# A graph network block on one core: row loads, statistics and first messages in another order ahead of the gathers

## The edit

The node rows are loaded in four issues with three semaphores instead of two issues with one. The batch-norm vectors (bnv) are loaded right behind them with a semaphore of their own, ahead of the other constants. VectorE's batch-norm scales and the whole layer norm stand ahead of the pass count. Transposes, copies, relus and message products go quarter by quarter (four tiles, 512 columns), with the product of a quarter behind the transposes of the next. The transposes use banks 0 to 3 of ps and the products banks 4 to 7.

```diff
-            sp.wait_ge(S["s_zero"], 2)
-            ld(ROW[:, 0:NT - 1, :], A["x"][0:(NT - 1) * P, :].rearrange("(t p) d -> p t d", p=P), "s_x")
-            ld(ROW[0:LAST, NT - 1, :], A["x"][(NT - 1) * P:N, :], "s_x")
+            sp.wait_ge(S["s_zero"], 1)
+            for c, (a, b) in enumerate(((0, 4), (4, 8), (8, NT - 1))):
+                ld(ROW[:, a:b, :], A["x"][a * P:b * P, :].rearrange("(t p) d -> p t d", p=P), f"s_x{c}")
+            ld(ROW[0:LAST, NT - 1, :], A["x"][(NT - 1) * P:N, :], "s_x2")
+            ld(bnv.rearrange("p v c -> p (v c)"), A["bnv"], "s_bnl")
             ld(ident, A["ident"], "s_const")
             ld(iota8, A["iota8"], "s_const")
-            ld(bnv.rearrange("p v c -> p (v c)"), A["bnv"], "s_const")
+            sp.wait_ge(S["s_zero"], 2)
...
# ScalarE
             rows_and_std(0)
-            cols_out(0)
-
-            act.wait_ge(col[0], 8)
             act.wait_ge(S["s_bn"], 1)
-            for k in range(2):
-                act.activation(LT[:, k, :], YT[:, k, :], ACT.Relu, bias=bnb[:, k:k + 1],
-                               scale=bns[:, k:k + 1]).then_inc(S["s_lt"], 1)
+
+            def message(c):
+
+                act.wait_ge(S["s_msg"], c + 1)
+                act.activation(MT[:, 512 * c:512 * c + 512], ps[0:H, 4 + c, :], ACT.Relu, bias=bnb[0:H, 2:3],
+                               scale=bns[0:H, 2:3]).then_inc(S["s_mt"], 1)
+
             for c in range(4):
-                act.wait_ge(S["s_msg"], c + 1)
-                act.activation(MT[:, 512 * c:512 * c + 512], ps[0:H, c, :], ACT.Relu, bias=bnb[0:H, 2:3],
-                               scale=bns[0:H, 2:3]).then_inc(S["s_mt"], 1)
+                for k in range(2):
+                    act.wait_ge(colT[0], 2 * c + k + 1)
+                    act.activation(YT[:, k, 512 * c:512 * c + 512], ps[:, 2 * c % 4 + k, :], ACT.Copy).then_inc(col[0], 1)
+                for k in range(2):
+                    act.wait_ge(col[0], 2 * c + k + 1)
+                    act.activation(LT[:, k, 512 * c:512 * c + 512], YT[:, k, 512 * c:512 * c + 512], ACT.Relu,
+                                   bias=bnb[:, k:k + 1], scale=bns[:, k:k + 1]).then_inc(S["s_lt"], 1)
+                if c:
+                    message(c - 1)
+            message(3)
...
# TensorE
-            to_cols(0)
-            for c in range(4):
-                pe.wait_ge(S["s_lt"], 2)
+            def message(c):
+
+                pe.wait_ge(S["s_lt"], 2 * c + 2)
                 for k in range(2):
-                    mm = pe.matmul(ps[0:H, c, :], w1g[:, k, :], LT[:, k, 512 * c:512 * c + 512],
+                    mm = pe.matmul(ps[0:H, 4 + c, :], w1g[:, k, :], LT[:, k, 512 * c:512 * c + 512],
                                    start=(k == 0), stop=(k == 1))
                 mm.then_inc(S["s_msg"], 1)
+
+            for c in range(4):
+                for k in range(2):
+                    pe.wait_ge(lny[0], 4 * c + 4)
+                    if c >= 2:
+                        pe.wait_ge(col[0], 2 * c + k - 3)
+                    for t in range(4):
+                        tr = pe.transpose(ps[:, 2 * c % 4 + k, t * P:(t + 1) * P], YROW[:, 4 * c + t, k * P:(k + 1) * P],
+                                          ident)
+                    tr.then_inc(colT[0], 1)
+                if c:
+                    message(c - 1)
+            pe.wait_ge(S["s_npass"], 1)
+            message(3)
...
# VectorE, in layer_norm(0)
+                    elif t in (0, 4, 8):
+                        dve.wait_ge(S[f"s_x{t // 4}"], 16 * NLOAD[f"s_x{t // 4}"])
...
# VectorE, ahead of the edge loop
-            dve.wait_ge(S["s_span"], 2)
-            link(dve.tensor_reduce(span[0:1, 1:2], ps[0:1, 7, 0:125], AX.X, ALU.max))
-            link(dve.tensor_copy(npassI[0:1, 1:2], span[0:1, 1:2]))
-            link(dve.tensor_scalar(npassI[0:1, 1:2], npassI[0:1, 1:2], 3, None, ALU.arith_shift_right))
-            dve.tensor_scalar(npassI[0:1, 0:1], npassI[0:1, 1:2], 1, None, ALU.add).then_inc(S["s_npass"], 1)
-
-            dve.wait_ge(S["s_const"], 16 * NLOAD["s_const"])
+            dve.wait_ge(S["s_bnl"], 16)
             dve.tensor_scalar(bnt, bnv[:, 3, :], EPS, None, ALU.add).then_inc(S["s_bnvar"], 1)
...
-            dve.wait_ge(S["s_x"], 32)
             layer_norm(0)
+            dve.wait_ge(S["s_span"], 2)
+            link(dve.tensor_reduce(span[0:1, 1:2], ps[0:1, 7, 0:125], AX.X, ALU.max))
+            link(dve.tensor_copy(npassI[0:1, 1:2], span[0:1, 1:2]))
+            link(dve.tensor_scalar(npassI[0:1, 1:2], npassI[0:1, 1:2], 3, None, ALU.arith_shift_right))
+            dve.tensor_scalar(npassI[0:1, 0:1], npassI[0:1, 1:2], 1, None, ALU.add).then_inc(S["s_npass"], 1)
```

More of the change, by code:

```diff
@@ L271, in build @@
         S = {n: sem(n) for n in (
-            "s_zero", "s_idx", "s_const", "s_x", "s_w0", "s_lod", "s_lo", "s_npass", "s_dve", "s_span",
+            "s_zero", "s_idx", "s_bnl", "s_const", "s_x0", "s_x1", "s_x2", "s_w0", "s_lod", "s_lo", "s_npass", "s_dve", "s_span",
             "s_bnvar", "s_bnstd", "s_bn", "s_lt", "s_msg", "s_mt", "s_mtr", "s_mrow", "s_mtab",
@@ L283, in build @@
             "s_wb", "s_wbe", "s_wct", "s_wcol", "s_hh", "s_he", "s_yy", "s_out", "s_store", "s_base1")}
-        lnr = [[sem(f"{w}{n}") for n in range(4)] for w in ("rowT", "row", "lnvar", "lnstd", "lny", "colT", "col", "xt")]
+        lnr = [[sem(f"{w}{n}") if n or w not in ("rowT", "row", "xt") else None for n in range(4)]
+               for w in ("rowT", "row", "lnvar", "lnstd", "lny", "colT", "col", "xt")]
         rowT, row, lnvar, lnstd, lny, colT, col, xtd = lnr
@@ L716, in _ @@
                     n = 8 * i + t
-                    tr = pe.transpose(ps[:, 4 + i, t * H:(t + 1) * H], MT[:, n * P:(n + 1) * P], ident[0:H, 0:H])
+                    tr = pe.transpose(ps[:, i, t * H:(t + 1) * H], MT[:, n * P:(n + 1) * P], ident[0:H, 0:H])
                 tr.then_inc(S["s_mtr"], 1)
@@ L1157, in _ @@
                 dve.tensor_copy(MROW[:, 8 * i:8 * i + 8, :].rearrange("p t h -> p (t h)"),
-                                ps[:, 4 + i, :]).then_inc(S["s_mrow"], 1)
+                                ps[:, i, :]).then_inc(S["s_mrow"], 1)
             def centre(w, g, c):
```

## The program it belongs to

```python
xn = _layernorm(x, axis=-1)                    # x: 2000 x 256
# _L0_gnn_ref, H = 64, 64000 edges
xn = _bn(x, g_in, be_in, m_in, v_in)
layer_input = jax.nn.relu(xn)
msg = layer_input[node_in] @ w1 + b1
msg = jax.nn.relu(_bn(msg, g_msg, be_msg, m_msg, v_msg))
kern = jax.nn.relu(edge_input @ kw1 + kb1) @ kw2 + kb2
kern = kern.reshape(-1, H + 1, H)
msg = jnp.einsum('ejk,ek->ej', kern[:, 1:, :], msg) + kern[:, 0, :]
update = jax.ops.segment_sum(msg * edge_weight[:, None], node_out, num_segments=N)
...
# then two more layer norms, a linear layer, a second edge network,
# linear attention and a top-k feed-forward layer
```

## The kernel as it stood

| what | value |
|---|---|
| measured time, median of 3 runs | 1863.68 us (1863.09 to 1864.45) |
| profiled execution, its span | 2285.7 us |
| PE busy | 1697.3 us (74%) |
| DVE busy | 951.6 us (42%) |
| ACT busy | 654.0 us (29%) |
| POOL busy | 956.8 us (42%) |
| mean granted TensorE clock | 0.776 |
| clock in 0 to 20, 20 to 40, 40 to 60, 60 to 80 us | 1.00, 0.87, 0.76, 0.50 |

### Profiler output for the unedited kernel

The page is one execution under the profiler, slowest core; times in us unless marked ns, Lnnn a source line. Parts: engine busy times, 40 slices in busy tenths (PEclk is TensorE's granted clock), DMA queues, the critical chain, the costliest instruction groups (busy, mean ns, idle before and its releaser), DMA issues.

```text
span 2285.7 us, 35842 instructions
## 1 busy us (share of the span) xinstructions
PE 1697.3 (74%) x11519; PEld 981.8 (43%) x11519; DVE 951.6 (42%) x2352; ACT 654.0 (29%) x2149; POOL 956.8 (42%) x1008
## 2 busy tenths in 40 slices
PE   3567677776777765757768787878778887889699
PEld 1344344444444443523434343444334443447448
DVE  5234334433332324724434343444444434446583
ACT  2222222222222221423333233333333323222330
POOL 0656565655555551044444444444444444420000
PEclk8577787787887786867867677777777767679799
DMA  5222222222222221232222222222222222210001
GB/s 181 64 58 58 61 63 57 63 62 63 58 63 62 63 58 38 91 100 65 64 69 63 62 64 69 68 62 69 62 66 70 69 70 69 69 41 19 1 0 36
DMA packets 78941, 142.23 MB, mean 62 GB/s; under 512 B 25483, under 2 KB 33963, under 8 KB 78249
## 3 DMA queue, kind: packets, MB, share of 16 engines
q0 software_dynamic: 40128, 81.99, 14.1%
q1 hardware_dynamic: 38632, 57.99, 8.5%
HBM read 135.22 MB, written 4.67 MB: 61 GB/s over the span
## 4 chain that ended last, share of the span: by engine, by line
PE 43%; another core or an unknown queue 26%; DVE 13%; issue 9%; ACT 6%; DVEq 2%; DMA 1%; SPq 0%; ACTq 0%
PE ps L936 6%; PE ps L944 5%; PE ps L766 4%; PE ps L923 4%; DVE arena L1356 4%; PE ps L954 3%; PE ps L1093 2%; PE ps L1084 2%; PE ps L968 2%; DVE arena L1223 2%; PE ps L1024 2%; PE ps L793 2%; ACT wfT L587 1%; DVE arena L1354 1%
## 5 line engine op out<-in xcount | busy, mean ns | idle before, releaser
L423 POOL DMA_INDIRECT arena<-utab,src x500 | 474.1, 948 | 683.9 <-DVE arena L1356 420.2
L413 POOL DMA_INDIRECT ring<-mtab,src x500 | 480.5, 961 | 391.7 <-issue 185.5
L1223 DVE TENSOR_TENSOR arena<-ps,ring 128x1024 f32<-128x1024 f32 x125 | 153.1, 1225 | 486.8 <-ACT ring L480 232.9
L936 PE MATMUL ps<-arena 64*128 64x256 f32 x1016 | 203.1, 534 | 146.5 <-DVE arena L1356 88.9
L572 ACT ACTIVATE arena<-ps 128x512 f32<-128x512 f32 x193 | 116.7, 604 | 615.8 <-PE ps L923 353.7
L1346 DVE TENSOR_TENSOR arena<-arena,ps 128x40 f32 x512 | 100.4, 196 | 439.2 <-remote 279.7
L954 PEld LDWEIGHTS ps<-small,arena 128*128 128x128 f32 x1270 | 193.6, 234 | 94.6 <-issue 88.0
L766 PE MATMUL ps<-arena,ring 128*64 128x128 f32 x2000 | 197.9, 333 | 41.5 <-issue 41.0
L1356 DVE TENSOR_TENSOR arena<-ps,arena 128x768 f32<-128x768 f32 x252 | 228.4, 948 | 0.0
L923 PE MATMUL ps<-arena 64*64 64x256 f32 (+1 forms) x1544 | 168.3, 513 | 73.5 <-ACT arena L572 54.1
L944 PE MATMUL ps<-arena 128*32 128x512 f32 x1008 | 208.6, 842 | 10.9 <-issue 8.6
(11 more groups left out here) (223 smaller groups left out, 2035.7 us busy)
## 6 DMA issues: line engine op xcount, KB each, us to landing
arena<-in_eaT SPq DMA_DIRECT2D x125, 256.0 KB
ring<-mtab,src POOLq DMA_INDIRECT x500
arena<-utab,src POOLq DMA_INDIRECT x500
arena<-in_rbf SPq DMA_DIRECT2D x132, 32.0 KB
ring<-in_fw SPq DMA_DIRECT2D x2, 1024.0 KB, 5.8
utab<-arena SPq DMA_DIRECT2D x1, 2048.0 KB, 7.5
XT<-in_xT SPq DMA_DIRECT2D x2, 1000.0 KB
arena<-in_x SPq DMA_DIRECT2D x1, 1920.0 KB, 9.6
```

The source lines that it names most:

```text
L413: pool.indirect_dma_start(MR[:, n % 4, k, 0:H], None, mtab, bass.IndirectOffsetOnAxis(ap=src[:, 4 * n + k:4 * n + k + 1], axis=0)).then_in ...
L423: pool.indirect_dma_start(G1[:, n % NSLOT, k, :], None, utab, bass.IndirectOffsetOnAxis(ap=src[:, 4 * n + k:4 * n + k + 1], axis=0)).then_ ...
L936: mm = pe.matmul(ps[:, 2 + h, a * D:(a + 1) * D], R3[hs, c:c + P], m4[hs, :], start=True, stop=True)
L1223: dve.tensor_tensor(RM[:, n % 2, :, :, :], ps[:, 1, 0:P].rearrange("p (t q) -> p t q", t=4).unsqueeze(3).broadcast_to([P, 4, KH, WIN]), SW ...
```

## On the chip

Faster: a run takes 0.54% less time than it did.

| kernel | measured time, median of 5 runs | ratio to before (95% interval) |
|---|---|---|
| before | 1863.68 us (1863.04 to 1864.45) | |
| changed | 1852.98 us (1851.60 to 1855.15) | 0.9946 (0.9934 to 0.9958) |

The changed kernel is 10.7 us faster by the medians; the interval of the ratio stands for 7.8 to 12.3 us of 1863.7. The profiled execution of before (span 2285.7 us) is longer than any measured one, that of the changed kernel (1853.3 us) is not. So busy shares and spans of the two pages can't be set against each other, and only the head, up to the first gathers, is compared here, where most lines have the same durations in both.

The account below looks back on a forecast made before the run. The prediction took the serial chain up to the message table as the bound: 3.5 us from earlier statistics plus 4.9 us from quarters, together 8.4 us, passed on to the end, giving 1855.5 us, range 1850 to 1861.

Parts of the forecast that it names:

- The two terms: Head, up to the message table: 3.5 us saved by starting the input statistics earlier, 4.9 us by working in quarters.
- The earlier statistics: VectorE's input statistics, gated by the batch-norm vectors, start at about 12.2 instead of 15.87 us; 3.5 us saved.
- The row load in parts: Node-row load at the start: its three parts bring nothing more, since all rows have landed by then.
- The quarters: First transpose to last table copy: overlapping TensorE and ScalarE by quarters takes about 18 instead of 22.9 us; 4.9 us saved.
- The conditions that were to stay out of the way: Edge stage: bulk of weights through near 35 us, window-start broadcast issued at 33.98 taking 4.2 us; neither stops it.
- The way to the other side: Edge loop: stall to 79.81 and clock fall not tied to table, head's saving waited away; 1865 us (within 0.2%: 0.13).

## Review

### Why the prediction was right

The prediction was 1855.5 us with a range of 1850 to 1861, and the kernel took 1852.98. Its mechanism held: a shorter chain ahead of the table of messages, passed on to the end. Its sum was 8.4 us for the table, and the table moved by 9.3 us. The two terms were off in opposite directions, 0.3 us too much and 1.2 us too little, so part of how close the total came is luck; the 1.2 us come from an addition that doesn't fit its own terms (see the quarters).

**The main cause.** Everything up to the table of messages was one chain. GpSimd's first gather waits for the stored table, and VectorE's way into the edge loop starts behind its last copy into the table. The change shortens that chain: the store of the table moved from 48.91 to 39.59 us, the first gather and the first product of the edge loop moved with it by 9.3 us, and the measured time fell by 10.7 us (7.8 to 12.3), on a second chip by 9.4. With 9.4 us of work that nothing reads put in front of the table in the changed kernel, the table was back at 49.34 us and the time at 1864.31 us, against 1862.49 of before on that chip. The gain comes from the earlier end of that chain. That extra work stood on VectorE and held up the table and VectorE's way into the loop alike, so how much each of the two counts isn't separated.

Why nothing behind it eats the gain up is seen in the gathers. These lines give GpSimd's 500 gathers of the first edge loop (shortest, median and longest in ns, then the start of the first and the last), in the changed kernel and in the one with 9.4 us of delay:

```profile
L416 POOL DMA_INDIRECT ring<-mtab,src x500: 940/944/3109, 44.8 to 676.7; - x167
...
L416 POOL DMA_INDIRECT ring<-mtab,src x500: 940/944/3110, 54.5 to 686.2; - x167
```

They take 631.9 and 631.7 us from the first to the last, 1.27 us each: GpSimd works through them nearly back to back, so the loop's last gather moves with its first. In all seven profiled executions other than that of before it was 631.6 to 633.9 us.

**The earlier statistics: 3.5 us forecast, 3.2 us in the trace.** The step said that the batch-norm vectors, loaded ahead of the other constants, let VectorE start at 12.2 instead of 15.87 us. It started at 12.68. The forecast took their time from issue to landing from before, 5.1 us, but right behind the rows they took 6.6 us. Though issued 1.04 us sooner they landed near 12.7 us, no sooner than before (7.14 and 5.1 make 12.2). The whole gain is that VectorE no longer waits for the last constant and for the pass count. Those two also cost nothing where they went: the pass count is worked out at 26.50 to 27.3 us, in a stretch in which VectorE waits for TensorE until 37.94. With the earlier statistics alone the table was stored at 45.48 us, 3.4 us earlier.

**The row load in parts: nothing forecast.** The statistics began at 14.03, straight behind the operation before them. The transfers of the changed kernel (size, median us from issue to landing):

```profile
arena<-in_x SPq DMA_DIRECT2D x2, 512.0 KB, 6.8
arena<-in_x SPq DMA_DIRECT2D x1, 896.0 KB, 8.3
...
arena<-in_x SPq DMA_DIRECT2D x1, 80.0 KB, 9.2
```

The third, of 896 KB, was issued at 2.66 and so was there at about 11.0 us; the last 80 KB, issued at 3.27 and counted on the same semaphore, at about 12.5. VectorE's last wait ahead of the statistics was for the batch-norm vectors, until 12.68, not for a part of the rows. The earlier start of the loads that the edit allows brought nothing either: the first rows were issued at 1.64 us in both kernels. Loading the rows in one piece with all else changed wasn't tried; that it would cost nothing is read from these lines only.

**The quarters: 4.9 us forecast, 6.1 us in the trace.** This is the term that was too small. From the first transpose to the store of the table before took 22.97 us and the changed kernel 16.82; with the quarters alone it was 16.87. The forecast gave four quarters with their hand-overs 14 us and the last message, transposes and copy 2.5 to 3 us. That makes 16.5 to 17 us, and yet it went on with "about 18". The parts were right: from the first transpose to the start of the last message took 14.5 us (22.77 to 37.30), and the rest to the end of the last copy 2.3. Added up as they stood, they would have saved 5.9 to 6.4 us here and 9.4 to 9.9 us in all.

The pace was the forecast one too. ScalarE is busy without a break: two copies in 1.07 us, two activations in 1.53 and a message in 0.78 (neighbouring records overlap by about 0.1) come round every 3.03 us; its copies begin at 26.67, 29.70 and 32.72. The forecast had 3.2. TensorE is only just quicker: its four matmul instructions (1.93 us) and eight transposes (1.10) come round every 2.89 us.

The forecast didn't price TensorE's clock by itself; for the four instructions of a quarter it allowed 1.7 to 2.3 us, the upper figure being a quarter of the 9.34 us of before. Stretches of before (busy time of PE, PEld, DVE, ACT and POOL, then the granted clock, the share of the DMA engines and GB/s):

```profile
32.50:37.20 4.70, 0.00 (x0) 0.00 (x0) 0.00 (x0) 4.65 (x4) 0.00 (x0) 0.77 0.45 49
37.20:41.50 4.30, 4.27 (x5) 1.21 (x6) 0.00 (x0) 0.55 (x1) 0.00 (x0) 0.50 0.03 10
41.50:47.00 5.50, 5.50 (x20) 1.96 (x18) 0.00 (x0) 2.15 (x4) 0.00 (x0) 0.97 0.00 0
```

and the same of the changed kernel:

```profile
26.80:32.00 5.20, 5.18 (x20) 2.23 (x21) 0.43 (x3) 5.20 (x9) 0.00 (x0) 1.00 1.03 428
32.00:37.20 5.20, 4.37 (x16) 1.38 (x13) 0.00 (x0) 3.88 (x7) 0.00 (x0) 1.00 0.31 120
```

In before TensorE had nothing to do for 4.8 us while ScalarE made two wide activations. The granted clock fell in that gap, and the products ran at 0.50 (1.2 GHz) until 41.5 us: 9.34 us for 16 instructions. In quarters TensorE waits 0.8 us at most and keeps 1.00 (2.4 GHz): 1.93 + 1.93 + 1.93 + 1.90 = 7.7 us for the same 16. With 41 transposes that nothing reads filling the gap of before, the clock stayed at 1.00, the products took 7.08 us, and the table was stored 2.3 us earlier on their account.

So of the quarters' 6.1 us about 2.3 are clock, and the rest, about 3.8 us, is by subtraction the overlap of ScalarE and TensorE. Up to some 0.8 us of that rest may come from the first transposes, which sped up sooner in the kernel with the 41: counted from its first transpose, that kernel stored the table after 19.8 us, 3.0 us more than the quarters alone. The split also hangs on the order in which the two are counted. At the lower clock a quarter would hold TensorE for about 5.2 us, an estimate from 0.86 us for each of its four instructions, as in before between 37.2 and 41.5 us, and 1.76 us for its eight transposes, as among the first 16 of the changed kernel; TensorE, and not ScalarE, would then set the pace. The Trainium skill ("TensorE: Matmul & The Clock Gate", section "What's actually happening") says that the default state of the array's clock is throttled and that activity releases it. The fall from 1.00 to 0.50 behind the idle gap, and its absence where the gap was filled, agree.

**The conditions that were to stay out of the way did.** The broadcast of the window starts was issued at 34.21 us in the changed kernel (33.98 in before), and the first use of it came at 49.30 us. VectorE went from the last copy into the centring of the weights without a wait, so the weights that it needs had landed by 39.5 us.

**The way to the other side was built on an oddity of one recording.** The forecast gave a small chance to the case that a stall in the edge loop, up to 79.81 us in the trace of before, absorbs the gain ahead of the loop. In that trace the third product of the loop came 17.6 us after the first. In the changed kernel it came 6.0 us after (52.94 and 58.95), and 6.0 us as well in the six other profiled executions, among them the one of before with 22 added transposes (61.78 and 67.79). So the stall is put down to the profiled execution of 2285.7 us, not to the kernel; before wasn't profiled a second time.

**What stays open.** The earlier statistics alone saved 0.07% (-0.04% to 0.19%) and the quarters alone 0.21% (0.07% to 0.34%) in measured time, less than the 3.4 and 6.2 us of their tables at the middle of the intervals; they agree with them only at the edges. In their profiled executions the 500 gathers took 633.9 and 633.6 us, 1 to 2 us more than the 631.6 to 632.6 of the other five, which fits, but is one execution each. And 10.7 us measured against 9.3 us in the trace is within the interval. The runs don't show whether a microsecond more or less is lost or won behind the table.

### What to carry to other kernels

Ahead of a long loop, find the one result that the loop's first transfers wait for, and count the time in which each engine before it stands idle for another; what is taken out there comes off the end if the loop then runs at a pace of its own, as the gathers did here (9.3 us of the table, 9.4 and 10.7 us of the end). Ask of each early wait what it needs: here a wait for the last constant held up work that needed one small vector. When stages are cut into quarters to overlap them, a TensorE that no longer idles also keeps its clock, and that part should be priced too, from rows at either level.

### What the runs showed of the hardware that was not expected

TensorE's instructions were slow at first while the profile's granted clock read 1.00. In before the transposes lasted 421 ns each from 25.9 to 30.9 us and 272 ns from about there on. In the kernel with 41 transposes added, the first change from 421 to 272 ns came near 29 us, on the same code up to there, and the first 32 took 5.39 instead of 6.45 us. In the changed kernel they lasted 418 ns at first and the turn came near 26 us; later groups of 8 took 1.10 us where the first 16 had taken 3.52, that is 137 against 220 ns each. So the granted clock at the very start of a kernel is to be checked against the duration of one instruction, and when this first speed-up comes can differ by 2 us with the same code up to it. The Trainium skill ("TensorE: Matmul & The Clock Gate", section "Seeing it yourself") warns that clock events in traces have been seen to be unreliable; this case has such a stretch.
